# Scales and scalars in the rows of x, and the context in four transfers with 8,192-byte rows

## The diff under test

x, the gate and up scales (2 x 28 words for each partition) and the six scalars (the same in every row) are joined on the host into rows of 1,086 words, read by one transfer; the tiles `x1`, `gus` and `scal` become views of it. Their two separate transfers and semaphores go. The context is laid out on the host so that two of its tiles lie side by side in a row of 8,192 bytes, and comes in four transfers of 1 MB, one for each slot, with one semaphore for two tiles. `down_s` stays a transfer of its own.

```diff
--- before.py
+++ after.py
@@ -53,18 +53,18 @@
     return pieces
 
 
-def flamingo_block(nc, x, ctx_in, gate_up, down, gate_up_s, down_s, scalars, out):
-    H = x.shape[1]
+def flamingo_block(nc, x, ctx_in, gate_up, down, down_s, out):
+    H = down_s.shape[1]
     FT = gate_up.shape[0]
     KT = H // P
+    X_ROW = H + 2 * FT + 6
     GROUPS = FT // GROUP
-    assert x.shape[0] == P and H == 2 * BANK and FT % GROUP == 0
+    assert tuple(x.shape) == (P, X_ROW) and H == 2 * BANK and FT % GROUP == 0
     HALVES = [slice(n * BANK, (n + 1) * BANK) for n in range(2)]
 
 
     DOWN = down_pieces(FT)
     PIECES = FT + len(DOWN)
-    ctx_rows = ctx_in.rearrange("(k p) n -> k p n", p=P)
     CTX_SLOTS = KT // 2
     block_end = [max(FT + i for i, piece in enumerate(DOWN) if piece[0] == b) for b in range(len(DOWN_BLOCKS))]
 
@@ -103,7 +103,10 @@
             "p (k n) -> p k n", k=KT)
 
         q_ctx = w16[:, RING - CTX_SLOTS:, :].rearrange("p s n -> p (s n)").rearrange("p (k n) -> p k n", k=KT)
-        x1 = sb("x1", [P, H], F32)
+        x_row = sb("x_row", [P, X_ROW], F32)
+        x1 = x_row[:, 0:H]
+        gus = x_row[:, H:H + 2 * FT].rearrange("p (a f) -> p a f", a=2)
+        scal = x_row[:, H + 2 * FT:X_ROW]
         xq = sb("xq", [P, H], F32)
         a_q = sb("a_q", [P, H], F16)
         aT = sb("aT", [P, 2, KT, P], F16)
@@ -120,14 +123,12 @@
         scaled = sb("scaled", [P, BANK], F32)
 
         ident = sb("ident", [P, P], F16)
-        scal = sb("scal", [P, 6], F32)
         S1, Z1, S2, Z2 = (scal[:, j:j + 1] for j in range(4))
         der = sb("der", [P, 18], F32)
         (R1, R2, C1, C2, KC, CC, CC2, CCK, TX, TF, BND, POW, IPW, DSC, MG, MU, NG, NU) = (
             der[:, j:j + 1] for j in range(18))
         max_in = der[:, 14:16]
         max_out = sb("max_out", [P, 2], F32)
-        gus = sb("gus", [P, 2, FT], F32)
         gs_eff = sb("gs_eff", [P, FT], F32)
         us_eff = sb("us_eff", [P, FT], F32)
         stats = sb("stats", [P, 2, 6], F32)
@@ -137,9 +138,7 @@
         unmagic = sb("unmagic", [P, 1], F32)
 
         x_in = sem("x_in")
-        consts_in = sem("consts_in")
-        ctx_arrived = [sem(f"ctx_arrived{k}") for k in range(KT)]
-        gus_in = sem("gus_in")
+        ctx_arrived = [sem(f"ctx_arrived{s}") for s in range(CTX_SLOTS)]
         down_row_in = sem("down_row_in")
         piece_in = [sem(f"piece_in{p}") for p in range(PIECES)]
         out_done = sem("out_done")
@@ -193,10 +192,9 @@
 
         @block.sync
         def _(sp):
-            sp.dma_start(x1[:, :], x).then_inc(x_in, 16)
-            for k in range(KT):
-                sp.dma_start(ctx_stage[:, k, :], ctx_rows[k]).then_inc(ctx_arrived[k], 16)
-            sp.dma_start(gus[:, :, :], gate_up_s).then_inc(gus_in, 16)
+            sp.dma_start(x_row[:, :], x).then_inc(x_in, 16)
+            for s in range(CTX_SLOTS):
+                sp.dma_start(stage[:, s, :].bitcast(F32), ctx_in[s]).then_inc(ctx_arrived[s], 16)
             sp.dma_start(down_row[:, :], down_s).then_inc(down_row_in, 16)
 
             for p in range(PIECES):
@@ -316,7 +314,7 @@
                 return nc.scalar.activation(dst, src, ACT.Identity, scale=scale, bias=bias)
 
             def ctx_affine_tile(k):
-                act.wait_ge(ctx_arrived[k], 16)
+                act.wait_ge(ctx_arrived[k // 2], 16)
                 affine(ctx_stage[:, k, :], ctx_stage[:, k, :], R2, Z2).then_inc(ctx_affine, 1)
 
             def cast(p):
@@ -332,8 +330,7 @@
                 nc.scalar.copy(w16[:, p % RING, 0:half],
                                stage[:, (p + CTX_SLOTS) % STAGE, 0:half]).then_inc(act_cast, 1)
 
-            act.dma_start(scal[:, :], scalars.partition_broadcast(P)).then_inc(consts_in, 16)
-            act.wait_ge(consts_in, 16)
+            act.wait_ge(x_in, 16)
             nc.scalar.activation(der[:, 8:10], scal[:, 4:6], ACT.Tanh).then_inc(tanh_ready, 1)
             act.wait_ge(recip_ready, 1)
             ctx_affine_tile(0)
@@ -503,7 +500,6 @@
 
             dve.wait_ge(x_in, 16)
             token_stats()
-            dve.wait_ge(consts_in, 16)
             V.reciprocal(R1, S1)
             V.reciprocal(R2, S2).then_inc(recip_ready, 1)
             V.tensor_scalar(C1, Z1, -1.0, QMID, ALU.mult, ALU.add)
@@ -539,7 +535,6 @@
             ctx_to_integers(KT - 1, clipped)
             cast(0)
 
-            dve.wait_ge(gus_in, 16)
             V.tensor_reduce(MG, gus[:, 0, :], AX.X, ALU.max)
             V.tensor_reduce(MU, gus[:, 1, :], AX.X, ALU.max)
             V.tensor_reduce(NG, gus[:, 0, :], AX.X, ALU.min)
@@ -622,16 +617,23 @@
 
     shared = {
         "gate_up": np.concatenate([by_tile(gate_t), by_tile(up_t)], axis=2).reshape(FT, P, 2 * KT * P),
-        "gate_up_s": np.stack([get[f"L0_ffn_{n}_s"].reshape(FT, P).T for n in ("gate", "up")], axis=1),
         "down_s": get["L0_ffn_down_s"].reshape(1, H),
-        "scalars": np.concatenate([get[n] for n in (
-            "L0_xattn_x1_scale", "L0_xattn_x1_zp", "L0_xattn_x2_scale", "L0_xattn_x2_zp", "g_xattn", "g_ffn")]),
     }
+    scalars = np.concatenate([get[n] for n in (
+        "L0_xattn_x1_scale", "L0_xattn_x1_zp", "L0_xattn_x2_scale", "L0_xattn_x2_zp", "g_xattn", "g_ffn")])
+    per_row = np.concatenate([get[f"L0_ffn_{n}_s"].reshape(FT, P).T for n in ("gate", "up")]
+                             + [np.broadcast_to(scalars, (P, scalars.size))], axis=1)
     for b, block in enumerate(DOWN_BLOCKS):
         shared[f"down{b}"] = by_block(*block)
     tokens = x.reshape(CORES, P, H)
+
+    def ctx_slots(c):
+
+        return c.reshape(KT // 2, 2, P, H).transpose(0, 2, 1, 3).reshape(KT // 2, P, 2 * H)
+
     per_batch = CORES // B
-    cores = [{"x": tokens[c], "ctx": ctx[c // per_batch], **shared} for c in range(CORES)]
+    cores = [{"x": np.concatenate([tokens[c], per_row], axis=1), "ctx": ctx_slots(ctx[c // per_batch]), **shared}
+             for c in range(CORES)]
     cores = [{f"in_{k}": np.ascontiguousarray(v) for k, v in core.items()} for core in cores]
 
     nc = bacc.Bacc("TRN2", target_bir_lowering=False, num_devices=1)
@@ -640,6 +642,6 @@
     out = nc.dram_tensor("out", [P, H], F32, kind="ExternalOutput").ap()
     flamingo_block(nc, args["in_x"], args["in_ctx"], args["in_gate_up"],
                    [args[f"in_down{b}"] for b in range(len(DOWN_BLOCKS))],
-                   args["in_gate_up_s"], args["in_down_s"], args["in_scalars"], out)
+                   args["in_down_s"], out)
     results = run_bass_kernel_spmd(nc, cores, core_ids=list(range(CORES))).results
     return np.concatenate([results[c]["out"] for c in range(CORES)]).reshape(B, S, H)
```

## The program it belongs to

```
def fake_quant(x, s, z): return (clip(round(x / s + z), 0, 255) - z) * s
# x (2, 512, 1024), ctx (2, 1024, 1024), gate_t and up_t (3584, 1024) int32, down_t (1024, 3584) int32
x = x + tanh(g_xattn) * (fake_quant(layernorm(x), x1_scale, x1_zp) @ fake_quant(ctx, x2_scale, x2_zp))
h = layernorm(x)
hidden = silu(h @ (gate_t * gate_s[:, None]).T) * (h @ (up_t * up_s[:, None]).T)
x = x + tanh(g_ffn) * (hidden @ (down_t * down_s[:, None]).T)
```

## Where the time went without the edit

| | us |
|---|---|
| median of 2 runs | 158.94 (158.92 to 158.95) |
| the profiled execution | 159.29 |
| its span, slowest core (core 4) | 157.5 |
| spans of all cores | 154.4 to 157.5 |
| PE busy | 115.5 (73%) |
| DVE busy | 89.9 (57%) |
| ACT busy | 78.7 (50%) |
| DMA queue of SyncE, share of the 16 engines | 93.7% |

### Profiler output for the unedited kernel

How to read it: one execution, slowest core, us unless ns; L and a number is a source line. 1 busy time by engine, 2 the same in 40 slices (tenths; PEclk the granted TensorE clock), 3 DMA queues, 4 the chain that set the end, 5 groups by cost and what they waited for, 6 DMA issues and landing times.

```text
span 157.5 us, 2391 instructions; the slowest of 8 cores (154.4 to 157.5 us)
## 1 busy us (share of the span) xinstructions
PE 115.5 (73%) x864; PEld 78.2 (50%) x864; DVE 89.9 (57%) x205; ACT 78.7 (50%) x112; POOL 2.5 (2%) x9
## 2 busy tenths in 40 slices
PE   0003998987799999996877586768598697786880
PEld 0003962485688888874654464546233223233560
DVE  0488449998998887547536465466373113612251
ACT  3086279806458666446534464455364224423350
POOL 1000003000000000000000000000000000000000
PEclk9999999999988888888888888888768888888888
DMA  4899999999999999999999999999999999999940
GB/s 84 276 289 325 325 309 358 341 327 347 345 333 331 362 341 337 335 337 343 302 312 329 347 316 345 347 345 327 347 331 375 331 334 354 339 337 303 314 162 21
DMA packets 8941, 49.47 MB, mean 314 GB/s; under 512 B 1249, under 2 KB 1761, under 8 KB 4450
## 3 DMA queue, kind: packets, MB, share of 16 engines
q1 hardware_dynamic: 8786, 49.32, 93.7%
q10 hardware_dynamic: 144, 0.00, 0.0%
HBM read 48.79 MB, written 0.52 MB: 313 GB/s over the span
## 4 chain that ended last, share of the span: by engine, by line
DMA 59%; PE 14%; issue 11%; DVE 10%; ACT 4%; POOL 0%; POOLq 0%; DVEq 0%
DMA stage<-in_gate_up 32%; DMA stage<-in_down 26%; PE ps L288 7%; PE ps L236 4%; ACT w L332 3%; DVE w L439 2%; DVE stage L433 2%; PE ps L309 1%; PE ps L258 1%; DVE x L554 1%; DVE stats L413 1%; DVE aT L533 1%; DVE y_parts L567 1%; ACT aT L353 1%; ACT y_parts L369 0%
## 5 line engine op out<-in xcount | busy, mean ns | idle before, releaser
L288 PE MATMUL ps<-xT,w 128*128 128x256 f16 x448 | 60.3, 302 | 11.6 <-ACT w L332 10.7
L332 ACT CAST w<-stage 128x1024 f16<-128x1024 int32 (+6 forms) x48 | 44.7, 937 | 43.5 <-DMA stage<-in_down 22.7
L288 PEld LDWEIGHTS ps<-xT,w 128*128 128x128 f16 x448 | 46.8, 107 | 24.9 <-issue 7.9
L458 DVE CAST w<-stage 128x1024 f16<-128x1024 int32 (+6 forms) x48 | 29.8, 625 | 47.5 <-DMA stage<-in_down 24.5
L309 PE MATMUL ps<-w,hid 128*128 128x512 f16 (+2 forms) x168 | 33.0, 358 | 9.4 <-ACT w L332 9.3
L309 PEld LDWEIGHTS ps<-w,hid 128*128 128x128 f16 x168 | 15.1, 109 | 27.4 <-ACT w L332 15.9
L236 PE MATMUL ps<-ident 128*128 128x128 f16 x192 | 12.8, 233 | 15.0 <-POOL ident L221 14.5
L236 PEld LDWEIGHTS ps<-ident 128*128 128x128 f16 x192 | 12.3, 106 | 15.4 <-POOL ident L221 14.5
L385 ACT ACTIVATE silu<-gate,gs_eff 128x128 f32<-128x128 f32 x28 | 9.7, 393 | 7.2 <-DVE gate L471 7.2
L316 ACT ACTIVATE stage<-stage,scal,der 128x1024 f32<-128x1024 f32 x8 | 9.6, 1233 | 2.6 <-DMA stage<-in_ctx 2.6
L471 DVE TENSOR_REDUCE gate<-ps 128x256 f32<-128x512 f32 x14 | 9.6, 686 | 1.2 <-PE ps L288 1.2
(11 more groups left out here) (63 smaller groups left out, 34.1 us busy)
## 6 DMA issues: line engine op xcount, KB each, us to landing
stage<-in_gate_up SPq DMA_DIRECT2D x28, 1024.0 KB, 22.3
stage<-in_down SPq DMA_DIRECT2D x7, 1024.0 KB, 26.9
stage<-in_down SPq DMA_DIRECT2D x7, 768.0 KB, 23.3
stage<-in_ctx SPq DMA_DIRECT2D x8, 512.0 KB, 11.4
stage<-in_down SPq DMA_DIRECT2D x2, 448.0 KB, 19.3
x<-in_x SPq DMA_DIRECT2D x1, 512.0 KB, 5.3
stage<-in_down SPq DMA_DIRECT2D x1, 320.0 KB, 17.6
stage<-in_down SPq DMA_DIRECT2D x1, 256.0 KB, 15.4
```

Of the source, the lines that this page charges most:

```text
L288: mm = pe.matmul(ps[:, bank + a, j * 2 * P:(j + 1) * 2 * P], weights[:, a, k, :], xT[:, k, :, :].rearrange("p m c -> p (m c)"), start=(k = ...
L332: nc.scalar.copy(w16[:, p % RING, 0:half], stage[:, (p + CTX_SLOTS) % STAGE, 0:half]).then_inc(act_cast, 1)
L458: V.tensor_copy(w16[:, p % RING, half:words], stage[:, (p + CTX_SLOTS) % STAGE, half:words]).then_inc(dve_cast, 1)
```

## Expected

The prediction took the DMA engines to bound the kernel. 158.94 us less 1.2 for the faster stream gave 157.7, stated as 157.8 us for doubt about the early rate's cause, range 156.5 to 159.1.

## On the chip

Faster: a run takes 0.5% less time than it did.

| | before | after |
|---|---|---|
| median, us (runs) | 159.34 (41) | 158.54 (42) |
| ratio, 95% interval | | 0.995 (0.9934 to 0.9965) |
| the profiled execution, us | 159.29 | 159.28 |
| its span, slowest core, us | 157.5 | 157.5 |
| DMA packets of that core | 8941 | 8077 |

The account below looks back on a forecast made before the run.

Parts of the forecast that it names:

- The transfers bound the kernel; time won in the stream reaches the end if the queue never runs dry: Whole stream: transfers' busy share 0.98 to 1.02; some 5 MB, 15 us of work, wait, so the gain should carry through.
- ctx at 8,192-byte rows moves at 332 to 344 GB/s instead of 310, 0.9 to 1.3 us: Loading of ctx: its 4.19 MB take 12.2 to 12.6 us in wide rows instead of 13.5, 0.9 to 1.3 us less.
- The removed small transfers, 0.1 us: In the transfer stream: dropping two small transfers may add a few tenths to the gain; counted as 0.1 us.
- The late context tiles are absorbed by the warm-up: Front: first tile about 1.5 us later, third perhaps 1 to 2, hidden because TensorE turns warm-up matmuls until 20.1 us.
- The sum: Whole kernel: 158.94 - 1.2 = 157.7 us, said as 157.8 since the early rate may partly be the cores' common start.

## Looking back

### Why the time was right and its reason was not

The main cause of the 0.8 us is that the scalars' own transfer is gone: 128 packets of 24 bytes (144 on that queue in all) that ran beside the rows of x. With that transfer alone put back into the changed kernel, the time was 1.0016 (0.9985 to 1.0048) of the kernel before, and no gain was left; with a transfer of only one such packet in its place it was 0.9927 (0.9899 to 0.9955).

- *The transfers bound the kernel; time won in the stream reaches the end if the queue never runs dry.* It held. The DMA share stays at 0.97 to 1.03 from 4 to 100 us on the slowest core. Of the seven kernels measured whose weights come in wide rows, those that had moved more megabytes by 20 us were, nearly in that order, the faster ones: 5.39, 5.36 and 5.31 MB for ratios of 0.995, 0.9927 and 0.994; 5.28 for 0.9968; 5.20 for 1; 5.08 and 5.03 for 1.0051 and 1.0016. Each figure is the mean of the cores in one execution, and the cores lie up to 0.5 MB and more apart, so the order counts and not the third digit. The 0.19 MB of the change are some 0.55 us at 339 GB/s, two thirds of the gain.
- *ctx at 8,192-byte rows moves at 332 to 344 GB/s instead of 310, 0.9 to 1.3 us.* This is the step that failed. Those rates were taken from different stretches, and I laid the difference to the rows. With ctx in wide rows the stretches from 8 to 16 us still run at 306 and 307 GB/s on the mean of the cores, before it was 309 and 301; with the wide ctx rows alone it was 307 and 335. Most of the lower early rate stays whatever the width: while a core goes from 0.55 to 4.7 MB landed, which is ctx, wide rows save 0.2 us, 13.0 for 13.2 us with x and the small transfers as before and 14.1 for 14.3 us with them joined. The width's own price was measured where nothing else differs: with the gate/up weights in 4,096-byte rows the rate fell from 339 to 330 or 332 GB/s and the kernel took 1.0098 of the time before, 1.015 of the time after the change. For ctx that is an estimated 0.34 us, a third of the term. The ctx part alone gave 0.9968 (0.9939 to 0.9997), and beside the joined rows of x it adds nothing that can be seen, 0.995 for 0.994.
- *The removed small transfers, 0.1 us.* The other side of the same failure: the term was put at nearly nothing for no stated reason, and the scalars' transfer alone costs the changed kernel ten times as much. Between the changed kernel without and with the scalars' transfer lie 1.0016 - 0.995 = 0.66%, 1.05 us; with the two intervals that is 0.3 to 1.0%. The rows of x alone, with ctx left as before, gave 0.994 (0.9911 to 0.997). The row that could have warned stood in the page before: 144 packets on a queue of their own, while the stream moved 175 GB/s from 2 to 4 us.
- *The late context tiles are absorbed by the warm-up.* It held. The first tile is scaled 1.0 us later on the mean of the cores (9.3 for 8.3 us), where 1.5 was said, and the third 0.4 us later, where 1 to 2 were said, yet the gate/up matmuls start at 40.6 us for 40.4. With the ctx part alone the first tile came at 10.0 us and those matmuls at 39.6, with the joined rows of x alone at 7.6 and 40.8, so their start does not follow the first tile.
- *The sum.* 1.2 us was forecast for the change, less 0.1 for doubt, and 0.8 us came. The two errors, one term too large and one too small, nearly cancelled, and that is luck. The forecast also started from 158.94 us, the median of two executions, and the kernel before takes 159.34 over 41: of the 0.7 us between 157.8 and the measured 158.54, 0.4 come from there.

The Trainium skill, DMA: Bandwidth & Descriptors, under "Measured (HBM→SBUF, 128 partitions, SWDGE, issued from GpSimd)", puts the floor of a 4 KB transfer at 64 packets of some 10.5 ns. By that page's figure 128 packets would be an estimated 1.3 us. The trace does not agree: these transfers are issued by SyncE and ScalarE, and with the scalars' transfer right behind x, 2.3 to 2.8 us lie between the first and the last of its 128 packets. The same page, under "Specifications", asks for at least 512 bytes per transfer for full rate. The 24-byte packets are far below it and stop the queue, but the gate/up scales' packets, 224 bytes each and below it too, left core 0 at 205 GB/s or more in every 0.2 us, and core 6 at 164 or more. The rows of 4,096 bytes, far above, still ran 2 to 3% under those of 8,192.

What stays open: why the 24-byte packets are so slow. The 224-byte ones differ from them in three ways, in their size, in that each reads an address of its own while all 128 of the scalars read the same 24 bytes, and in that they came 17 us into the kernel and not at its start; no run separates these. The gate/up scales' own transfer (128 rows of 224 bytes) was not tried alone; from 16 to 20 us, where it ran, the cores moved 316 GB/s with it and 340 without it when ctx was left as before, which would be 0.1 MB, 0.3 us, and 332 after the whole change, 0.2 us. And the parts don't add up: with both small transfers kept and ctx in wide rows the kernel took 0.9968 of the time before, only 0.2% more than the changed kernel, and putting the scalars alone back cost 0.66%. So the 1.05 us is the price of that transfer in the changed kernel; how much of the 0.8 us is its share in the kernel before, and how much the scales', isn't shown.

### What to carry to other kernels

When the transfers bound a kernel, don't price a small transfer by its bytes: a table of six words sent to all 128 partitions by a transfer of its own cost the changed kernel about 1 us, as much as 350 KB of weights, and rode in the rows of a tile that was coming anyway at no cost that was seen. Nor by the count of its packets alone: 128 packets of 224 bytes in the same queue opened no gap. Look at the stream's rate in short slices while the transfer passes. Don't take the price of a row's width from two stretches of one trace that differ in more than the width; put the narrow rows where the steady stream is and compare the same stretch. Where fewer, larger transfers make the first work start later, look at what that work waits for besides before counting it as a loss.

### What the runs showed of the hardware that was not expected

- 128 packets of 24 bytes, all read from one address, stopped the other rows of their queue nearly completely for 0.9 to 1.35 us on the four cores looked at in slices, at 1 to 31 GB/s, while the engines' busy share read under 0.1 in nearly all of these slices: each packet is booked with 7 to 9 ns, so a share near 0 did not mean that nothing was queued.
- 128 packets of 224 bytes from 128 addresses, in the same queue some 17 us into the kernel, left no pause over 0.16 us between larger packets.
- Where x came 1.2 us earlier, ctx took 0.9 us longer: the time from 0.55 to 4.7 MB landed rose from 13.2 to 14.1 us, so most of an early lead was gone before ctx was in.
- A transfer of a single 24-byte packet on a second queue did no harm: 285 GB/s from 2 to 4 us, for 286 without it.
- Rows of 4,096 bytes ran 2 to 3% slower than rows of 8,192 in the steady stream, 330 to 332 for 339 GB/s.
- Without the small packets x landed on four of the eight cores near 4.4 us and on the other four near 5.9 us, and in a second kernel, with the one packet, again on the same four (cores 1, 2, 4 and 7) at 4.3 to 4.7 us and on the others at 5.7 to 6.2 us. With the gate/up weights in narrow rows, which come long after x, the four early ones were cores 1, 2, 5 and 7. No run here says why.
